# A two-layer graph network on eight cores: attention probabilities of six graphs transposed by DMA as fp16 halves

## What was changed

For graphs 0 to 5 the scaled probabilities are split by ScalarE (p_hi) and GpSimd (p_lo) into two fp16 halves, which take the place of the scores in SBUF. One DMA transpose per third (turn_p), of 128 x 1024 fp16, writes both transposed halves over the probabilities. The values are split as well (v_hi on ScalarE, v_lo on GpSimd), and the product with the values takes three fp16 terms. The probabilities of these graphs are scaled by 2^14 more, and the scale is taken out when the product is split. Graphs 6 and 7 keep the path through TensorE. The exponentials of graphs 4 to 7 now wait for the whole product oT of the graph before them in the set, and the scores for its turns. The whole timetable is new; the steps themselves, other than those shown, are as they were.

```diff
 TIMETABLE = """
...
-6:load_x 7:lin_bias1 2:min 4:xT 6:exp1 5:x1 6:att1 6:ctx1 0:p_scale1 7:ctx1 1:pT1 2:live 6:bn_ctx1 2:prob_scale
-6:aggr_ctx1 0:p_scale2 3:probs2 7:bn_ctx1 4:xT_hi 1:p_copy0 4:xT_lo 6:eps1 5:xT 6:root_ctx1 2:p_scale0 7:aggr_ctx1
...
+0:p_lo2 7:mask1 3:direct 6:mask1 0:turn_p0 7:side1 2:probs2 7:exp1 4:xT 5:xT 2:live 6:side1 7:att1 6:exp1 1:turn_p0
+2:inverse 3:scores0 6:att1 2:prob_scale 7:lin_bias1 6:lin1 2:p_scale0 4:xT_hi 5:xT_hi 4:xT_lo 5:xT_lo 3:scores1
+6:scale1 7:gain 0:turn_p1 4:qk_lo1 1:turn_p2 6:shift_ctx1 6:norm1 7:sum 3:p_scale0 2:p_hi1 3:p_hi0 3:p_scale1 4:qk_lo2
+6:p_copy0 6:p_copy1 4:turn_p2 3:add 4:oT 6:p_copy2 7:p_scale0 4:o_hi 5:add 7:p_scale1 1:result 7:p_scale2 2:aggr_out
...
@@ -112,6 +115,8 @@
 
 LAST_GRAPH = 7
 BLOCK = 32
+TURNED = (0, 1, 2, 3, 4, 5)
+P_SCALE = 2.0 ** 14
 
 PAIR = 2
 M_STEPS = [f"m{l}_{c}" for l in range(2) for c in range(CHUNKS)]
...
+        v_halves = sets("v_halves", [P, 2, H], F16)
...
             ("minus_max", "minus_min", "live", "row_sum", "inverse_sum", "prob_scale"))
+
+        def third_halves(n, k):
+
+            return scores_or_probsT[n % SETS][:, k * HB:(k + 1) * HB, :].rearrange("p h n -> p (h n)").bitcast(F16)\
+                .rearrange("p (q n) -> p q n", q=2)
+
+        def third_turned(n, k):
+
+            return probs[n % SETS][:, k * HB:(k + 1) * HB, :].rearrange("p h n -> p (h n)").bitcast(F16)\
+                .rearrange("p (q h n) -> p q h n", q=2, h=HB)
 
         def x1_of(n):
...
+        def turned(n):
+
+            return 16 * THIRDS * len([m for m in TURNED if m % SETS == n % SETS and m <= n])
+
+        def o_scale(n):
+
+            return 1.0 / (W_SCALE * P_SCALE) if n in TURNED else 1.0
 
         def bank(n, use, a=0, b=512):
...
 
+            def turn(n, k):
+
+                sp.wait_ge(p_lo_ready.sem, p_lo_ready.at(n, f"p_lo{k}"))
+                sp.dma_start_transpose(third_turned(n, k).rearrange("p q h n -> p (q h) n"),
+                                       third_halves(n, k).rearrange("p q n -> p (q n)"))\
+                  .then_inc(probs_turned[n % SETS], 16)
+
             def store(n):
 
...
 
+            def o_product_of_halves(n):
+
+                s = n % SETS
+
+                pe.wait_ge(probs_turned[s], turned(n))
+                pe.wait_ge(v_lo_ready.sem, v_lo_ready.at(n, "v_lo"))
+                bank_free(n, "oT")
+                to = bank(n, "oT")
+                for c in range(HC):
+                    for term, (v_half, p_half) in enumerate(((HI, HI), (HI, LO), (LO, HI))):
+                        for g in range(GROUPS):
+                            h = c * GROUPS + g
+                            last = pe.matmul(to[g * D:(g + 1) * D, c * P:(c + 1) * P],
+                                             v_halves[s][:, v_half, h * D:(h + 1) * D],
+                                             third_turned(n, h // HB)[:, p_half, h % HB, :],
+                                             start=(term == 0), stop=(term == TERMS - 1))
+                last.then_inc(filled.sem, 1)
+
             def o_product(n):
+                if n in TURNED:
+                    o_product_of_halves(n)
+                    return
 
                 s = n % SETS
 
...
@@ -755,7 +813,7 @@
                 stage_free(act, n)
                 if n >= SETS:
 
-                    act.wait_ge(filled.sem, filled.at(n - SETS, f"pT{k}"))
+                    act.wait_ge(filled.sem, filled.at(n - SETS, "oT"))
                 act.wait_ge(dve_took.sem, dve_took.at(n, f"third{k}"))
                 for h in range(k * HB, (k + 1) * HB):
...
@@ -784,7 +842,23 @@
                 if n >= SETS:
 
                     act.wait_ge(filled.sem, filled.at(n - SETS, "y"))
-                copied(n, "oT", oT[HI][n % SETS][:, :, :], chunks(n, "oT"))
+                copied(n, "oT", oT[HI][n % SETS][:, :, :], chunks(n, "oT"), o_scale(n))
+
+            def v_hi(n):
+                s = n % SETS
+
+                act.wait_ge(dve_took.sem, dve_took.at(n, "v"))
+                if n >= SETS:
+
+                    act.wait_ge(filled.sem, filled.at(n - SETS, "oT"))
+                act.activation(v_halves[s][:, HI, :], v[s][:, :], ACT.Copy).then_inc(v_hi_ready.sem, 1)
+
+            def p_hi(n, k):
+
+                act.wait_ge(min_ready.sem, min_ready.at(n, "min"))
+                act.wait_ge(probs_scaled.sem, probs_scaled.at(n, f"p_scale{k}"))
+                act.activation(third_halves(n, k)[:, HI, :], flat(probs[n % SETS][:, third_heads(k), :]), ACT.Copy)\
+                   .then_inc(p_hi_ready.sem, 1)
 
...
-                    dve.wait_ge(filled.sem, filled.at(n - SETS, "oT"))
+                    dve.wait_ge(v_lo_ready.sem, v_lo_ready.at(n - SETS, "v_lo"))
                 biased(n, "v", v[n % SETS][:, :], BV)
...
-                    dve.wait_ge(filled.sem, filled.at(n - SETS, "oT"))
+                    dve.wait_ge(probs_turned[s], turned(n - SETS))
                 dve.wait_ge(filled.sem, filled.at(n, FILLS["direct"][-1]))
...
                 dve.wait_ge(own.sem, own.latest((n, "live"), (n, "inverse")))
                 dve.scalar_tensor_tensor(out=prob_scale[s][:, :], in0=live[s][:, :],
-                                         scalar=1.0 / W_SCALE, in1=inverse_sum[s][:, :],
+                                         scalar=P_SCALE if n in TURNED else 1.0 / W_SCALE, in1=inverse_sum[s][:, :],
                                          op0=ALU.mult, op1=ALU.mult).then_inc(own.sem, 1)
+
+            def o_low(n):
+                hi, lo = (oT[h][n % SETS][:, :, :] for h in (HI, LO))
+
+                dve.wait_ge(act_took.sem, act_took.at(n, "oT"))
+                dve.scalar_tensor_tensor(out=lo, in0=chunks(n, "oT"), scalar=o_scale(n), in1=hi,
+                                         op0=ALU.mult, op1=ALU.subtract).then_inc(dve_took.sem, 1)
 
             def add(n):
...
                     .then_inc(probs_scaled.sem, 1)
+
+            def p_lo(n, k):
+
+                pool.wait_ge(p_hi_ready.sem, p_hi_ready.at(n, f"p_hi{k}"))
+                pool.tensor_tensor(third_halves(n, k)[:, LO, :],
+                                   probs[n % SETS][:, third_heads(k), :].rearrange("p h n -> p (h n)"),
+                                   third_halves(n, k)[:, HI, :], ALU.subtract).then_inc(p_lo_ready.sem, 1)
+
+            def v_lo(n):
+                s = n % SETS
+
+                pool.wait_ge(v_hi_ready.sem, v_hi_ready.at(n, "v_hi"))
+                pool.tensor_tensor(v_halves[s][:, LO, :], v[s][:, :], v_halves[s][:, HI, :], ALU.subtract)\
+                    .then_inc(v_lo_ready.sem, 1)
 
             pool.memset(ident[:, :], 0.0)
```

More of the change, by code:

```diff
@@ L39 @@
 TIMETABLE = """
[L40 to L79, removed]
@@ L85 @@
[L85 to L94, removed]
@@ L95 @@
-4:p_copy0 4:pT2 4:p_copy1 1:root_out 0:y 3:p_copy2 4:p_copy2 6:scores1 6:probs0 6:scores2 0:add 6:min 7:direct 4:oT 3:oT
-5:p_scale0 7:scores0 7:scores1 6:live 6:probs1 6:v 7:v 3:o_hi 3:o_lo 6:probs2 4:o_hi 5:p_scale1 6:inverse 7:probs0
-6:v_bias 6:prob_scale 3:y 5:p_scale2 5:residual 6:p_scale0 6:p_scale1 5:pT0 7:probs1 7:scores2 5:v 0:bn_out 6:pT0 5:pT1
-3:add 0:aggr_out 7:probs2 4:o_lo 7:min 7:inverse 6:p_copy0 0:var_out 7:live 2:bn_out 5:p_copy0 6:pT1 6:p_scale2 5:pT2
-7:prob_scale 0:root_out 6:pT2 5:v_bias 7:p_scale0 3:bn_out 6:p_copy1 7:v_bias 4:y 6:p_copy2 7:pT0 2:aggr_out 3:aggr_out
@@ L100 @@
-1:result 4:add 0:result 7:p_scale1 5:p_copy1 2:var_out 3:var_out 7:p_scale2 6:oT 5:p_copy2 6:o_hi 5:oT 7:pT1 6:o_lo
-7:pT2 4:bn_out 2:root_out 6:y 7:p_copy0 5:o_hi 5:o_lo 7:p_copy1 3:root_out 4:aggr_out 2:result 3:result 7:p_copy2 6:add
-1:store 4:var_out 7:oT 6:bn_out 2:store 7:o_hi 6:aggr_out 5:y 7:o_lo 6:var_out 4:root_out 6:root_out 0:store 7:y1
-4:result 5:add 3:store 6:result 5:bn_out 7:add1 7:y0 5:aggr_out 7:add0 5:var_out 7:bn_out1 6:store 7:bn_out0 5:root_out
-7:aggr_out 7:var_out 7:root_out 5:result 4:store 7:result1 7:result0 5:store 7:store1 7:store0
+0:load_w1 3:load_xT 3:x_hi 0:w_hi1 2:load_xT 3:x_lo 0:load_w0 0:load_xT 2:x_hi 1:load_xT 0:w_hi0 0:load_w2 0:w_lo1
@@ new lines @@
+0:w_lo0 0:load_w3 3:load_adj 2:x_lo 0:x_hi 2:m0_0 1:x_hi 0:w_hi2 0:load_w4 0:first_x_lo 0:w_hi3 1:first_x_lo 0:w_lo2
+2:m_hi0_0 0:m0_0 0:w_hi4 0:w_lo3 0:w_lo4 0:load_w5 2:m0_1 0:m_hi0_0 0:m0_1 0:m0_2 1:load_adj 0:m_lo0_0 1:masks
+0:load_adj 2:m0_2 0:w_hi5 0:u_first0 1:u_first0 0:masks 2:load_adj 0:m_hi0_1 0:m_hi0_2 0:m_lo0_1 0:m_lo0_2 0:u0
+0:load_lin0_rows 1:u0 0:w_lo5 0:mask0 2:m_lo0_0 2:masks 2:m_hi0_1 1:mask0 2:m_hi0_2 0:side0 0:lin0 0:exp0 2:m_lo0_1
+3:edge_bias 1:side0 1:lin0 0:att0 0:lin_bias0 0:load_w9 0:ctx0 2:m_lo0_2 0:load_rows 1:lin_bias0 0:load_w8 0:bn_ctx0
@@ new lines @@
+0:aggr_ctx0 1:exp0 3:u_first0 1:edge_bias 1:att0 2:u_first0 3:masks 0:w_hi9 1:ctx0 0:load_w6 0:load_w7 0:root_ctx0
+1:bn_ctx0 0:eps0 3:u0 0:spread0 1:load_x 1:aggr_ctx0 2:u0 0:scale0 2:edge_bias 0:shift_ctx0 2:mask0 1:eps0 0:norm0
```

(33 more changed lines are left out.)

42 lines of the change are left out of this document (35 added, 7 removed).

## What the kernel has to compute

```python
def _L1_gnn_ref(x, encoding_bias, Wq, Wk, Wv, bv, Wo, bo):
    NUM_HEADS, HIDDEN, HEAD = 12, 384, 32
    q = (x @ Wq.T).reshape(B, N, NUM_HEADS, HEAD)
    k = (x @ Wk.T).reshape(B, N, NUM_HEADS, HEAD)
    v = (x @ Wv.T + bv).reshape(B, N, NUM_HEADS, HEAD)
    a = jnp.einsum('bnhd,bmhd->bhnm', q, k) * SCALE + encoding_bias[:, None, :, :]
    ...
    a = jax.nn.softmax(a, axis=-1)
    ...
    o = jnp.einsum('bhnm,bmhd->bnhd', a, v).reshape(B, N, HIDDEN)
    return o @ Wo.T + bo

x = _layernorm(x + _L0_gnn_ref(x, adj, ...), axis=-1)   # two layers of adj-masked attention, 384 wide
x = _layernorm(x + _L1_gnn_ref(x, adj, ...), axis=-1)
```

## The kernel as it stood

| | |
|---|---|
| time | 190.27 us, median of 3 runs (189.06 to 190.62) |
| span of the profiled execution, slowest core | 187.5 us (the eight cores: 186.1 to 187.5) |
| TensorE matmul busy | 175.0 us, 93% |
| TensorE weight load busy | 136.7 us, 73% |
| VectorE busy | 146.9 us, 78% |
| ScalarE busy | 123.9 us, 66% |
| GpSimd busy | 105.1 us, 56% |
| DMA | 13.23 MB, 71 GB/s mean; almost all before 100 us and in the last 15 us |
| the chain that ended last | TensorE 81%, VectorE 7%, all others 4% or less each |

### Profiler output for the unedited kernel

How to read it: one execution, slowest core, us unless ns; L and a number is a source line. 1 busy time by engine, 2 the same in 40 slices (tenths; PEclk the granted TensorE clock), 3 DMA queues, 4 the chain that set the end, 5 groups by cost and what they waited for, 6 DMA issues and landing times.

```text
span 187.5 us, 5971 instructions; the slowest of 8 cores (186.1 to 187.5 us)
## 1 busy us (share of the span) xinstructions
PE 175.0 (93%) x2162; PEld 136.7 (73%) x2162; DVE 146.9 (78%) x500; ACT 123.9 (66%) x380; POOL 105.1 (56%) x155
## 2 busy tenths in 40 slices
...
GB/s 118 248 304 319 152 271 133 35 164 21 130 286 22 117 26 3 0 0 87 2 3 2 3 0 5 0 3 0 3 0 5 5 0 3 0 0 7 45 151 143
DMA packets 7372, 13.23 MB, mean 71 GB/s; under 512 B 944, under 2 KB 5808, under 8 KB 7344
## 3 DMA queue, kind: packets, MB, share of 16 engines
...
## 4 chain that ended last, share of the span: by engine, by line
PE 81%; DVE 7%; issue 3%; DMA 3%; ACT 2%; POOL 1%; SPq 1%; POOLq 0%; DVEq 0%; ACTq 0%
PE psum L465 56%; PE psum L569 6%; PE psum L622 5%; PE psum L558 4%; PE psum L636 3%; DMA input_or_hT<-xT_dram 3%; PE psum L473 3%; DVE scores_or_probsT L966 3%; PE psum L611 3%; ACT input_or_hT L741 1%; DVE sidesT_lo L828 1%; DVE z L946 1%; POOL actT_lo L1081 1%; PE psum L544 1%; DVE bn L952 1%
## 5 line engine op out<-in xcount | busy, mean ns | idle before, releaser
L761 ACT ACTIVATE probs<-scores_or_probsT,minus_max 128x128 f32<-128x128 f32 x96 | 37.2, 391 | 5.6 <-DVE minus_max L966 5.5
L465 PE MATMUL psum<-actT_hi,w_sides_hi 128*128 128x256 f16 (+1 forms) x147 | 39.5, 271 | 1.2 <-POOL actT_lo L1081 1.2
L465 PE MATMUL psum<-actT_hi,w_sides_lo 128*128 128x256 f16 (+1 forms) x147 | 39.5, 270 | 0.0
L465 PE MATMUL psum<-actT_lo,w_sides_hi 128*128 128x256 f16 (+1 forms) x147 | 39.5, 270 | 0.0
L1143 POOL TENSOR_TENSOR probs<-probs,prob_scale 128x512 f32<-128x512 f32 x24 | 24.8, 1051 | 8.7 <-DVE prob_scale L999 8.5
L966 DVE CUSTOM_DVE_ANT_0 scores_or_probsT<-psum,edge_bias 128x128 f32<-128x128 f32 x96 | 21.4, 285 | 2.7 <-PE psum L611 2.4
L680 ACT ACTIVATE sidesT_hi<-psum 128x512 f16<-128x512 f32 x24 | 14.1, 591 | 14.1 <-PE psum L465 14.0
L828 DVE TENSOR_TENSOR sidesT_lo<-psum,sidesT_hi 128x512 f16<-128x512 f32 x24 | 16.1, 681 | 7.3 <-ACT sidesT_hi L680 7.3
L465 PE MATMUL psum<-x1T_hi,w_sides_hi 128*128 128x256 f16 x72 | 19.6, 273 | 0.0
L465 PE MATMUL psum<-x1T_lo,w_sides_hi 128*128 128x256 f16 x72 | 19.6, 273 | 0.0
L465 PE MATMUL psum<-x1T_hi,w_sides_lo 128*128 128x256 f16 x72 | 19.6, 273 | 0.0
...
## 6 DMA issues: line engine op xcount, KB each, us to landing
...
input_or_hT<-xT_dram SPq DMA_DIRECT2D x8, 192.0 KB, 4.6
x_nat<-x_dram SPq DMA_DIRECT2D x8, 192.0 KB, 3.8
...
probs<-weights_dram SPq DMA_DIRECT2D x4, 192.0 KB, 5.2
out_dram<-x SPq DMA_DIRECT2D x4, 192.0 KB, 2.2
```

Of the source, the lines that this page charges most:

```text
L465: last = pe.matmul(to, lhs(lh, t), rhs(rh, t), start=(t == 0 and k == 0), stop=(t == HC - 1 and k == 2))
L761: last = act.activation(probs[s][:, h, :], scores_or_probsT[s][:, h, :], ACT.Exp, bias=minus_max[s][:, h:h + 1], scale=-1.0, accum_out=row ...
```

## Timing with the edit

The kernel now needs 9.5% more time.

The kernel after takes 208.13 us (207.93 to 208.59, 4 executions) against 190.44 us before, measured beside it: ratio 1.0947, 95% interval 1.0835 to 1.1059. It is slower. In the four executions of after, four to six of the eight cores each had a mean granted TensorE clock of 0.842 to 0.851, the others 0.98 or more, and the time is that of the former. Of the four executions of before, one took 212.06 us and three 189.06 to 190.62; the ratio leaves out the 212.06, so it sets after with slowed cores against before without.

The account below looks back on a forecast made before the run. TensorE was taken to bound the kernel from 40 us on, with VectorE close behind from 100 to 175 us. Sum: 190.3 - 3.8 (VectorE's idle time) - 1 (new order) = 185.5 us, range 178.5 to 199.

Parts of the forecast that it names:

- 10.3 us less work on TensorE: TensorE, 100 to 175 us: fewer fp32 transposes and value products, less the added fp16 matmuls, save about 10.3 us net.
- VectorE's idle time: VectorE, 100 to 175 us: busy 71.2 of 75 us, so only its 3.8 idle us can be saved there.
- the new order: Timetable: the new order may pull about 1 us of VectorE's work forward, out of the stretch from 100 to 175 us.
- a granted clock of 1.00 throughout: TensorE, whole kernel: full clock taken as given; the prediction does not state it and gives it no size or chance.
- The gain at full clock: Whole kernel: 4.8 us gained, from 3.8 us of VectorE's idle time and 1 us from the new order.
- The groups of TensorE: TensorE, 100 to 175 us: transposes lose 9.7 of 12.9 us, fp32 value product 4.7 of 6.3; fp16 matmuls add 4.1.
- a second limit: GpSimd, 100 to 175 us: its 51.4 us become up to 79 unless the order moves some of it.
- VectorE's work as unchanged: VectorE: the change leaves its work as it was, busy 71.2 of 75 us from 100 to 175 us.
- The rival that was named: DMA transposes: some 5 us each, serialized, 18 need 90 us; kernel ends near 200 us. Slower by over 1%: 0.34.

## Afterwards

### Why the prediction was wrong

The prediction was 185.5 us, from 10.3 us less work on TensorE, of which VectorE's idle time would let 3.8 and the new order 1 more come through. The kernel took 208.13 us. Two steps failed: that TensorE would run at a granted clock of 1.00 throughout, and that VectorE's idle time from 100 to 175 us could be saved. A pair of cores is called fallen below when its mean granted clock is under 0.90.

**Main cause of the measured time: the granted clock.** In each of the four measured executions four to six cores had a mean granted clock of 0.842 to 0.851, and the slowest core sets the time. In the profiled execution the clock of these cores is 0.81 from 13 to 15 us until about 175 us, between the two levels 0.50 (1.2 GHz) and 1.00 (2.4 GHz); they took 205.5 to 206.1 us, the four at full clock 187.7 to 189.8 us. The main group of matmuls, 128x128 by 128x256 in fp16 (busy us, mean ns), on core 4 at 0.81 and on core 2 at 1.00:

```profile
L502 PE MATMUL psum<-actT_hi,w_sides_hi 128*128 128x256 f16 x141 | 42.8, 303 | 1.3 <-DVE w_sides_lo L887 1.3
```

```profile
L502 PE MATMUL psum<-actT_hi,w_sides_hi 128*128 128x256 f16 x141 | 38.5, 273 | 0.9 <-DVE w_sides_lo L887 0.9
```

When the same kernel was run again in a later measurement it took 192.37 to 193.39 us in three of four executions and 207.98 in the one in which a pair of cores fell. So the fall costs 15 us, and the change itself about 2 to 2.5: without a fallen pair the kernel before had a median of 191.05 us there, and the ratio was 1.013 (1.007 to 1.019). The prediction took the granted clock of 1.00 of the profile before as given, in its sum and in its range. That is the step that failed most. Before is not safe either: 20 of its 42 executions in three measurements took 212 to 218 us (in the 19 of them whose cores are on record a pair or two had fallen), and none of 13 in a fourth. So most of the step from 190.44 to 208.13 us is a fall of the clock that the kernel before shows as well. For after it was 5 of 8: four of four in the first measurement, where before took 212.06 us once in four, and one of four in a later one, where before had it in 12 of 25. If after falls as often as before did over all (20 of 42), all of the first four falling is a chance of about one in twenty; that would be bad luck, and whether it was is open.

The Trainium skill, "TensorE: Matmul & The Clock Gate", section "Seeing it yourself", describes a peak-current limiter that takes a whole die to 13/16 (81.2%) of the clock. The granted 0.81 agrees. That it takes the whole die does not: here the cores fell in pairs (0 and 1, 4 and 5, with 2, 3, 6 and 7 at 0.98 or more).

**What brings the fall on is only partly shown.** It came at 13 to 15 us, long before the first DMA transpose (118 us on core 2). Putting the opening of before (78 steps) into after left one execution of four fallen, putting the opening of after into before two of four. Doubling the 12 warm-up matmuls (products at the start whose result is not used), so that TensorE hardly pauses before the first real ones, gave no fallen pair in 10 executions of after and in 10 of before, where before with 12 had 7 of 13 and 12 of 25 on the same two chips. Over all kernels run on these two chips it was 3 of 42 executions with 24 warm-up matmuls and 23 of 50 with 12. So the longer warm-up lowers the odds. That the pause is the reason is argued and not shown: the edit also adds matmuls and moves what follows, and without any warm-up matmuls none of four executions fell. It isn't the whole of it either, as the 3 that fell with 24 show. Whether after falls more often than before is open: the counts (4 of 4 against 1 of 4, then 1 of 4 against 12 of 25) point both ways.

**The gain at full clock: forecast 4.8 us, measured a loss of 1.1 us or a little more.** With 24 warm-up matmuls in both, after takes 191.70 us (191.45 to 193.0) and before 190.56 us (189.88 to 190.86), ten executions each, on two chips; by their ratios to the unchanged before of the same chip (1.003 and 0.996) the loss is 1.4 us. The groups of TensorE changed as forecast: transposes 9.7 us less (12.9 to 3.2), product with the values 0.5 less (6.3 to 5.8). But the forecast took their sum for time on the engine, and TensorE's whole busy time fell by only 6.0 us, from 177.6 to 171.6. The busy times of both kernels (with 24 warm-up matmuls, before on core 4 and then after on core 2), and the shares of the chain that ended last, in the same order:

```profile
PE 177.6 (94%) x2186; PEld 139.6 (74%) x2186; DVE 146.9 (78%) x500; ACT 123.7 (65%) x380; POOL 105.2 (56%) x155
PE 171.6 (90%) x2186; PEld 130.2 (69%) x2186; DVE 150.9 (80%) x500; ACT 126.8 (67%) x386; POOL 132.0 (70%) x179
```

```profile
PE 83%; DVE 8%; issue 3%; POOL 3%; ACT 1%; POOLq 0%; DVEq 0%; ACTq 0%
PE 44%; DVE 31%; POOL 13%; issue 9%; ACT 1%; POOLq 0%; DVEq 0%
```

Part of the gap between 10.2 and 6.0 is that a matmul's record overlaps with the next: four transposes of before are recorded with 0.60 us, and the next product starts 0.44 us after the first of them (start, length):

```profile
152.00 0.60 PE L622 MATMUL psum<-ident,probs 128*128 128x128 f32 x4
152.44 0.27 PE L465 MATMUL psum<-x1T_hi,w_sides_hi 128*128 128x256 f16 x1
```

How much of the gap that is, and how much are short waits that are counted as busy, is open. Even the 6.0 us were not saved. The step that failed is that VectorE's idle time could be. The stretch from 100 to 175 us on core 2, both kernels with 24 warm-up matmuls, before and then after:

```profile
core 2: us, PE busy (x) PEld busy (x) DVE busy (x) ACT busy (x) POOL busy (x), PEclk, DMA share, GB/s
100.00:175.00 75.00, 73.20 (x955) 56.77 (x957) 71.20 (x278) 62.07 (x230) 51.08 (x61) 1.00 0.01 2
```

```profile
100.00:175.00 75.00, 67.53 (x971) 48.61 (x969) 71.22 (x274) 65.48 (x238) 68.91 (x77) 1.00 0.50 65
```

VectorE is at 71.2 of 75 us in both: its slack of 3.8 us did not shrink at all. TensorE's lost work turned into idle time (from 1.8 to 7.5 us), in waits like these (after with 24 warm-up matmuls, core 4, same stretch; engine and line, what it waited for, us, times, longest; "issue" is nothing that the profile shows):

```profile
PEld psum L502 <- issue: 4.4, 8, 2.0
PEld psum L648 <- issue: 4.4, 5, 1.8
PE psum L648 <- DVE qkT L903: 2.9, 3, 1.4
PEld psum L510 <- DVE input_or_hT L1006: 2.1, 2, 1.3
DVE z L1021 <- POOL z L1211: 2.0, 1, 2.0
...
PE psum L502 <- DVE oT_lo L1082: 1.6, 1, 1.6
```

The score matmuls wait for the halves of q and k from VectorE, the output product y for the low half of o, and VectorE in turn for GpSimd, which multiplies z, the input of a layer norm, by a row and adds another. All waits of matmuls (PE) in this stretch that are put down to VectorE add up to 6.2 us, of 7.4 idle; what held back the weight loads (PEld) that are put down to "issue" the trace does not show. No wait between 100 and 188 us is put down to a DMA. GpSimd went from 51.1 to 68.9 us. That it would be a second limit was forecast as a worry and not priced in the sum. The forecast also took VectorE's work as unchanged, and it was not: over the kernel its busy time rose from 146.9 to 150.9 us. Two of its groups, in the same stretch of core 2, before and then after:

```profile
L931 DVE TENSOR_SCALAR input_or_hT<-z,moments,ln_scale 128x384 f32<-128x384 f32 x4 | 2.2, 554 | 0.0
...
L984 DVE SCALAR_TENSOR_TENSOR live<-minus_min,minus_max 128x12 f32<-128x12 f32 x8 | 1.2, 156 | 0.0
```

```profile
L1006 DVE TENSOR_SCALAR input_or_hT<-z,moments,ln_scale 128x384 f32<-128x384 f32 x4 | 3.6, 903 | 0.0
...
L1059 DVE SCALAR_TENSOR_TENSOR live<-minus_min,minus_max 128x12 f32<-128x12 f32 x7 | 3.2, 460 | 0.0
```

554 became 903 ns and 156 became 460 ns for the same shapes. Most other groups of the stretch kept their time (the reduction over the scores 1742 and 1734 ns), and a few became shorter (z, 1069 to 940 ns). When GpSimd's scaling worked on 8 of the 128 columns of each head, the two groups shown were 742 and 300 ns and VectorE's busy time 148.7 us, so some of the rise comes with GpSimd's load.

**No single engine took TensorE's place.** VectorE has the largest new share of the chain (31%), but a reduction over 8 of the 128 columns of each head, which takes 11 us off VectorE (150.9 to 139.6 in the whole kernel), gave 2.2 us, the scaling of 8 of 128 columns, which takes 20 us off GpSimd (132.0 to 112.3), 1.6 us, and both together 2.3 us (against before on the same chip 1.7, 0.9 and 1.7 us, each within about 1 us). With both, the largest single share of the chain from 100 to 175 us is ScalarE's exponentials (15.4%). What holds the kernel at full clock is a fixed order in which TensorE, VectorE, ScalarE and GpSimd are busy 67, 71, 65 and 69 of 75 us and wait for each other; before, GpSimd had 24 us to spare there. That reading rests on these three cuts and the waits; another timetable was not tried, so that the order is the limit is argued and not shown.

**The rest of the loss**, about 1 us, is the opening. With 12 warm-up matmuls after had, in the three executions without a fallen pair, four or five cores at a mean of 0.977 to 0.984, which in the traces is a TensorE at 0.50 for some 3 us after a pause of 2 us; these cores took 190 to 192 us, most of the others 188 to 189. With 24 that is gone: 191.7 us instead of 193.

**The rival that was named** (DMA transposes of 5 us each that serialize and make 200 us) did not happen. A transpose landed in 3.4 us in the profiled execution, with 24 warm-up matmuls in 3.9 to 4.6 (medians of the cores), and no wait between 100 and 188 us is put down to one. The Trainium skill, "Advanced Engine Details and Errata", section "X-Bar Transpose (TRN2)", has transpose DMAs as fast as ordinary ones. Here 256 KB in 3.4 us is 75 KB per us, and a store of 192 KB in 2.0 us is 96: the transpose is about a fifth slower, so the trace agrees only roughly.
